# Top-8 experts: row weights through DRAM transfers in place of a TensorE product

### Which function is being tuned?

```python
probs = softmax(x @ gate_w)                       # 2048 x 32
w, sel = top_k(probs, 8); w = w / sum(w)          # weights of the chosen experts
# each expert takes at most C = 1024 tokens, in order
g, u = xg @ w_gate[e], xg @ w_up[e]               # 256 -> 96
y = (silu(g) * u) @ w_down[e]                     # 96 -> 256
out[token] += w_slot * y
x = x + out
```

### What was edited?

The 0/1 matrix and the product with it are gone. The 32 rows of weights (one copy, float32) are written to a DRAM scratch once per stage, and for each unit two transfers bring the rows of its one or two experts, broadcast over partitions, into a ring of four tiles; VectorE multiplies by that tile instead of by PSUM. The splits of the first two weight pieces move from the first block into the second, the cast of the choice to bf16 from VectorE to ScalarE, and the weight product of VectorE reads the comparison directly.

```diff
@@ first block, beside the layer norm
-                sp.wait_ge(s.rows_step, 16)
-                sp.dma_start(row_of[E:2 * E, :].bitcast(F32), row_of[0:E, :].bitcast(F32)).then_inc(s.rows_copied, 16)
-                sp.wait_ge(s.rows_copied, 16)
+                sp.wait_ge(s.even_in, 16)
+                sp.wait_ge(s.odd_in, 16)
...
-                step(nc.gpsimd.memset(row_of[:, :].bitcast(F32), 0.0))
-                step(nc.gpsimd.memset(weight_t[:, :].bitcast(F32), 0.0))
                 step(nc.gpsimd.tensor_copy(router_p[:, :, 0, :], router[:, :, :]))
-                rows = product[0:E, :, :].rearrange("p a n -> p (a n)")
...
-                for i in range(2):
-                    high, low = part_of(i)
-                    pool.wait_ge((s.even_in, s.odd_in)[i], 16)
-                    nc.gpsimd.tensor_copy(high, raw[:, i, :]).then_inc(s.piece_high, 1)
-                    pool.wait_ge(s.piece_high, i + 1)
-                    nc.gpsimd.tensor_tensor(low, raw[:, i, :], high, ALU.subtract)
@@ second block, transfers
+                def piece(i):
+                    sp.wait_ge(s.piece_ready, i - 1)
                     load_piece(sp, i, (s.even_in, s.odd_in)[i % 2])
+
+                def weight_rows(u):
+                    v, g, n, t = unit(u)
+                    first, inside = divmod((g * PER + t) * P, I)
+                    part = min(I - inside, P)
+                    if u >= RING:
+                        sp.wait_ge(s.product_ready, u - RING + 1)
+                    cols = slice(n * BANK, (n + 1) * BANK)
+                    sp.dma_start(rows[0:part, u % RING, :], w.rows[first, cols].partition_broadcast(part))\
+                        .then_inc(rows_in[u % RING], 16)
+                    sp.dma_start(rows[part:P, u % RING, :], w.rows[first + 1, cols].partition_broadcast(P - part))\
+                        .then_inc(rows_in[u % RING], 16)
+
+                for i in range(2, 6):
+                    piece(i)
+                sp.wait_ge(s.weight_copied, 4)
+                sp.dma_start(w.rows, weight_t[:, :]).then_inc(s.rows_out, 16)
+                sp.wait_ge(s.rows_out, 16)
+                for u in range(UNITS):
+                    weight_rows(u)
+                    v, g, n, t = unit(u)
+                    if g + 2 < GROUPS and n == 1 and t == 0:
+                        piece(3 * (g + 2))
+                        piece(3 * (g + 2) + 1)
+                    if 0 < g < GROUPS - 1 and n == 0 and t == PER - 1:
+                        piece(3 * (g + 1) + 2)
@@ second block, GpSimd
-                for i in range(2, 3 * GROUPS):
+                for i in range(3 * GROUPS):
@@ second block, TensorE
-                    if t == 0 and n == 0 and g > 0:
-                        pe.wait_ge(s.piece_ready, 3 * g)
+                    if t == 0 and n == 0:
+                        pe.wait_ge(s.piece_ready, 3 * g + 2)
...
-                    nc.tensor.matmul(psum[:, 4 + u % 2, :], row_of[:, (g * PER + t) * P:(g * PER + t + 1) * P],
-                                     weight_t[:, n * BANK:(n + 1) * BANK], start=True, stop=True).then_inc(s.spread, 1)
@@ second block, ScalarE
+                act.wait_ge(s.picked, 1)
+                nc.scalar.activation(chosen_b[:, :, :], chosen[:, :, :], ACT.Copy).then_inc(s.chosen_ready, 1)
@@ second block, VectorE
-                step(nc.vector.tensor_scalar(chosen[:, :, :], rest[:, :, :], 0.0, None, ALU.is_lt))
-                step.settle()
-                nc.vector.tensor_copy(chosen_b[:, :, :], chosen[:, :, :]).then_inc(s.chosen_ready, 1)
-                step(nc.vector.tensor_tensor(weight[:, :, :], prob[:, :, :], chosen[:, :, :], ALU.mult))
+                nc.vector.tensor_scalar(chosen[:, :, :], rest[:, :, :], 0.0, None, ALU.is_lt).then_inc(s.picked, 1)
+                step(nc.vector.scalar_tensor_tensor(out=weight[:, :, :], in0=rest[:, :, :], scalar=0.0, in1=prob[:, :, :],
+                                                    op0=ALU.is_lt, op1=ALU.mult))
...
-                for j in range(4):
-                    low = weight_t[E:2 * E, j * BANK:(j + 1) * BANK]
-                    dve.wait_ge(s.weight_high, j + 1)
-                    nc.vector.tensor_tensor(low, psum[E:2 * E, 4 + j, :], low, ALU.subtract)\
-                        .then_inc(s.weight_split, 1)
...
-                    dve.wait_ge(s.spread, u + 1)
...
-                    nc.vector.tensor_tensor(now, now, psum[:, 4 + u % 2, :], ALU.mult).then_inc(s.product_ready, 1)
+                    dve.wait_ge(rows_in[u % RING], 32 * (u // RING + 1))
+                    nc.vector.tensor_tensor(now, now, rows[:, u % RING, :], ALU.mult).then_inc(s.product_ready, 1)
```

More of the change, by code:

```diff
@@ L791, in experts_top8 @@
         weight = sb("weight", [P, TILES, E], F32)
-        weight_two = sb("weight_two", [P, TILES, 2, E], F32)
         raw = sb("raw", [P, 2, KD * GC], F32)
@@ L799, in experts_top8 @@
         silu = sb("silu", [P, 2, BANK], F32)
-        row_of = sb("row_of", [P, E * I], F32R)
-        weight_t = sb("weight_t", [P, TOKENS], F32R)
+        weight_t = sb("weight_t", [E, TOKENS], F32)
+        RING = 4
+        rows = sb("rows", [P, RING, BANK], F32)
         def load_piece(sp, i, sem):
@@ L830, in _ @@
                 step = Chain(pool, s.rows_step)
-                step(nc.gpsimd.memset(row_of[:, :].bitcast(F32), 0.0))
-                step(nc.gpsimd.memset(weight_t[:, :].bitcast(F32), 0.0))
                 step(nc.gpsimd.tensor_copy(router_p[:, :, 0, :], router[:, :, :]))
-                rows = product[0:E, :, :].rearrange("p a n -> p (a n)")
-                N = 2 * BANK
-                for r in range(3):
-                    step(nc.gpsimd.memset(rows, 1.0))
-                    step.settle()
[L839 to L850, removed]
-                for i in range(2):
-                    high, low = part_of(i)
-                    pool.wait_ge((s.even_in, s.odd_in)[i], 16)
-                    nc.gpsimd.tensor_copy(high, raw[:, i, :]).then_inc(s.piece_high, 1)
-                    pool.wait_ge(s.piece_high, i + 1)
-                    nc.gpsimd.tensor_tensor(low, raw[:, i, :], high, ALU.subtract)
+                step.settle()
+                step(nc.gpsimd.tensor_tensor(router_p[:, :, 1, :], router[:, :, :], router_p[:, :, 0, :], ALU.subtract))
+                step.settle()
         layer_norm(nc, sb, c, psum, x, normed, None, parts=tokens,
-                   aside=("router_in even_in odd_in piece_high rows_step rows_copied", first_pieces))
+                   aside=("router_in even_in odd_in rows_step", first_pieces))
         def unit(u):
@@ L864, in unit @@
             return v, g, n, t
-        with signals(nc, "even_in odd_in piece_high piece_ready dve_step logits_ready max_ready exp_ready "
-                         "chosen_ready count_ready weight_ready weight_turned weight_high weight_split up_ready "
-                         "silu_ready spread product_ready hidden_ready down_ready added") as s, nc.Block() as block:
+        with signals(nc, "even_in odd_in rows_out rows0 rows1 rows2 rows3 piece_high piece_ready dve_step logits_ready max_ready exp_ready "
+                         "picked chosen_ready count_ready weight_ready weight_turned weight_copied up_ready "
+                         "silu_ready product_ready hidden_ready down_ready added") as s, nc.Block() as block:
+            rows_in = (s.rows0, s.rows1, s.rows2, s.rows3)
@@ L869, in _ @@
             @block.sync
             def _(sp):
-                for i in range(2, 3 * GROUPS):
-                    if i >= 4:
-                        sp.wait_ge(s.piece_ready, i - 3)
+                def piece(i):
+                    sp.wait_ge(s.piece_ready, i - 1)
                     load_piece(sp, i, (s.even_in, s.odd_in)[i % 2])
+                def weight_rows(u):
[9 more added lines that the diff above has]
+                        .then_inc(rows_in[u % RING], 16)
@@ L879, in _ @@
             def _(pool):
-                for i in range(2, 3 * GROUPS):
+                for i in range(3 * GROUPS):
                     high, low = part_of(i)
-                    pool.wait_ge((s.even_in, s.odd_in)[i % 2], 16 * (i // 2))
+                    if i >= 2:
+                        pool.wait_ge((s.even_in, s.odd_in)[i % 2], 16 * (i // 2))
                     if i // 3 >= 2:
@@ L885, in _ @@
                     nc.gpsimd.tensor_copy(high, raw[:, i % 2, :]).then_inc(s.piece_high, 1)
-                    pool.wait_ge(s.piece_high, i - 1)
+                    pool.wait_ge(s.piece_high, i + 1)
                     nc.gpsimd.tensor_tensor(low, raw[:, i % 2, :], high, ALU.subtract).then_inc(s.piece_ready, 1)
@@ L926, in down @@
                     if t == 0 and n == 0:
-                        pe.wait_ge(s.piece_ready, 3 * g + 1)
+                        pe.wait_ge(s.piece_ready, 3 * g + 3)
                     pe.wait_ge(s.hidden_ready, u + 1)
@@ L950, in _ @@
                 mm.then_inc(s.count_ready, 1)
```

(26 more changed lines are left out.)

### What did one profiled run look like?

The page is one execution under the profiler, slowest core; times in us unless marked ns, Lnnn a source line. Parts: engine busy times, 40 slices in busy tenths (PEclk is TensorE's granted clock), DMA queues, the critical chain, the costliest instruction groups (busy, mean ns, idle before and its releaser), DMA issues. The chain is left out here.

```text
span 4417.0 us, 60221 instructions
## 1 busy us (share of the span) xinstructions
PE 3643.7 (82%) x23246; PEld 3064.2 (69%) x23246; DVE 2585.0 (59%) x4877; ACT 1492.8 (34%) x2734; POOL 1012.6 (23%) x714
## 2 busy tenths in 40 slices
PE   3899999999999999774555565886999969859998
PEld 3888888888888888662222454775888846548887
DVE  3566666666666666445767633443566655546665
ACT  2444445445444444333433332222111124421111
POOL 2122222222222221126767413004011020040100
PEclk7899999999999999886877786876999979969999
DMA  2000000000000000130000225541000043210000
GB/s 77 22 26 26 29 27 26 32 30 26 26 27 26 26 26 12 38 98 26 0 0 0 79 79 144 137 113 55 8 22 8 1 119 109 64 61 8 20 3 20
DMA packets 125467, 185.05 MB, mean 42 GB/s; under 512 B 47456, under 2 KB 93952, under 8 KB 121024
## 3 DMA queue, kind: packets, MB, share of 16 engines
q1 hardware_dynamic: 122112, 172.81, 13.4%
q0 software_dynamic: 3072, 8.39, 0.6%
HBM read 132.72 MB, written 47.14 MB: 41 GB/s over the span
## 5 line engine op out<-in xcount | busy, mean ns | idle before, releaser
L3592 DVE SCALAR_TENSOR_TENSOR conv<-psum,w_conv,conv 128x511 f32<-128x511 f32 (+2 forms) x576 | 424.5, 746 | 132.0 <-ACT conv L3479 118.4
L974 ACT ACTIVATE silu<-psum 128x512 f32<-128x512 f32 x192 | 114.8, 598 | 763.9 <-PE psum L911 763.9
L1208 PE MATMUL psum<-read,ident 128*128 128x512 f32 x256 | 176.8, 828 | 166.3 <-DVE read L1361 106.4
L1044 DVE TENSOR_TENSOR product<-silu,psum 128x512 f32<-128x512 f32 x192 | 131.8, 687 | 310.6 <-ACT silu L974 309.2
L1353 DVE TENSOR_TENSOR_SCAN state<-decay,drive 128x1024 f32<-128x1024 f32 x64 | 213.4, 3339 | 94.2 <-ACT decay L1273 87.4
L933 PE MATMUL psum<-downh,hiddenl 128*128 128x256 f32 x768 | 221.6, 289 | 25.0 <-DVE x L1034 16.4
L3479 ACT ACTIVATE conv<-psum,w_conv 128x512 f32<-128x512 f32 x192 | 130.9, 683 | 320.7 <-PE psum L3218 320.3
L3201 POOL TENSOR_TENSOR state<-state,gates 128x512 f32<-128x512 f32 x48 | 50.4, 1051 | 790.3 <-PE psum L3437 790.3
L1208 PEld LDWEIGHTS psum<-read,ident 128*128 128x128 f32 x256 | 59.3, 252 | 240.5 <-DVE read L1361 122.0
L1316 POOL TENSOR_TENSOR drive<-delta_x,b_row 128x1024 f32<-128x1024 f32 x64 | 200.2, 3133 | 90.4 <-ACT b_row L1257 89.9
L933 PE MATMUL psum<-downh,hiddenh 128*128 128x256 f32 x768 | 219.8, 286 | 0.0
(11 more groups left out here) (574 smaller groups left out, 10062.1 us busy)
## 6 DMA issues: line engine op xcount, KB each, us to landing
log_rows<-L_attn_a_rows SPq DMA_DIRECT2D x16, 1024.0 KB, 4.7
normed<-L_attn_a_rows SPq DMA_DIRECT2D x16, 1024.0 KB, 4.9
ks<-L_attn_a_stack_k SPq DMA_DIRECT2D x32, 448.0 KB, 7.0
raw<-L_ffn_experts SPq DMA_DIRECT2D x16, 768.0 KB, 4.5
L_attn_a_stack_k<-flat_k SPq DMA_DIRECT2D x24, 392.0 KB, 6.1
qs<-L_attn_a_stack_q SPq DMA_DIRECT2D x32, 280.0 KB, 5.8
qs<-L_attn_b_stack_q SPq DMA_DIRECT2D x32, 256.0 KB, 4.5
ks<-L_attn_b_stack_k SPq DMA_DIRECT2D x32, 256.0 KB, 4.9
```

The costliest lines, as they stand in the source:

```text
L974: nc.scalar.activation(silu[:, u % 2, :], psum[:, u % 2, :], ACT.Silu).then_inc(s.silu_ready, 1)
L1044: step(nc.vector.tensor_tensor(now, silu[:, u % 2, :], psum[:, 2 + u % 2, :], ALU.mult))
L1208: mm = nc.tensor.matmul(psum[:, y_bank(b, k), :], c.ident[:, :], read[:, g % 3, k * BANK:(k + 1) * BANK], start=(n == 0), stop=(n == N - 1))
L3592: ins = nc.vector.scalar_tensor_tensor(out=conv[:, h % 2, u, back:SEQ], in0=psum[:, unit_bank(h, u), 0:SEQ - back], scalar=w_conv[:, u % 3 ...
```

### What were the times without the change?

| what | value |
|---|---|
| median of 3 runs | 4402.95 us (4401.99 to 4451.68) |
| profiled execution | 4418.77 us, span 4417.0 us |
| busy share of the span: TensorE, VectorE, ScalarE, GpSimd | 82%, 59%, 34%, 23% |
| mean granted TensorE clock (share of full) | 0.882 |
| 3400 to 3500 us, first top-8 stage | TensorE 100.00 us busy, VectorE 61.79, ScalarE 13.15, clock 1.00 |
| 4300 to 4400 us, second top-8 stage | TensorE 100.00 us busy, VectorE 61.04, ScalarE 13.16, clock 1.00 |
| 3920 to 3930 us, before the router product | TensorE 0.74 us busy, VectorE 0.00, GpSimd 7.75, clock 0.50 |

### What was expected?

The prediction took TensorE to set the pace in both top-8 stages. From 4403 us it subtracted 37 for the units and 12 for the starts, giving 4354; it predicted 4352 us, range 4325 to 4382.

### What happened to the run time?

The kernel now needs 0.8% less time.

Median 4376.85 us against 4407.4 us before (20 executions of each), 30.6 us less; ratio 0.992, 95% interval 0.9895 to 0.9944, so 25 to 46 us less. Single executions of the kernel before lie between 4386.7 and 4451.7 us. The rest of the program, which no edit touches, moves too: outside the two top-8 stages it took 3375 to 3407 us in the eight traces (both kernels and six experiments), and 9 us more in the trace of the changed kernel than in that of the kernel before. So stretches of one stage are compared from here on. Where its code is the same, the layer norm block took 18.1 us and an ordinary unit 4.18 us in every trace; the stretch between the two varied by 4 us, as the experiments show.

A forecast was written before the change was run, and what follows sets the result against it.

The forecast's parts named there:

- The start: Start of each top-8 stage: earlier router product, less the new DRAM transfers, net gain 6 us per stage, 12 in all.
- TensorE paces the ordinary unit: In both top-8 stages the other engines wait for TensorE; removing the row-spreading product saves 0.23 us in nearly every unit.
- 80 of 96 units gain: Per stage, 16 units beginning a new accumulation gain nothing; 80 gain 0.23 us each, 18 us, 37 in all.
- a cost of the transfers in their landing time: Units: transfers should stay hidden; opposite case, VectorE waits 0.8 us more in 192 units, 4500 us; over 2% slower 0.04.
- the earlier end of GpSimd's work: First block of a stage: without row mask and two splits, the router product starts some 11 us earlier.
- the way through DRAM: Path to the first hidden rows: about 3.4 us to write, 2.3 us to read back, 6.5 us with issue.

### Why was the prediction right in direction and too large in size?

The measured gain comes from the pair that was forecast: a TensorE product less in every unit, and a shorter layer norm block. The medians differ by 31 us; in the two traces the top-8 stages lost 15.0 and 17.5 us. The main cause is the product. With one product put back per unit the units of the two stages took 444.7 and 445.5 us instead of 432.5 and 429.4; outside the units where the weight group changes that is 14.2 and 14.6 us. The start of the stage carries 9.4 and 8.7 us. Of the first gain 8.9 and 5.6 us were lost again at the changes of weight group, where GpSimd splits three new weight pieces into high and low parts and VectorE is held meanwhile.

The forecast was 4354 us by its sum, 4325 to 4382 us as its range. The measured 4376.85 us lies inside, near the upper end, and partly by luck: per stage the units gave 10 to 13 us less than forecast and the start 3 us more.

1. **TensorE paces the ordinary unit: right.** The product held it 0.23 us; the unit went from 4.41 to 4.18 us, and back to 4.41 with a product put back.

2. **"80 of 96 units gain": the count failed.** It took one unit per addition into x as paced by VectorE. Two are: 4.55 + 4.48 us before, 4.78 + 4.25 after, 9.03 both times. Two of the products with the 0/1 matrix lay beside VectorE's chain (two multiplications, cast, subtraction, addition, behind ScalarE's SiLU) and were free. So 64 units gain, 64 x 0.23 = 14.7 us per stage and not 18.4. With the splits of the later two weight groups left out the units took 411.2 and 411.7 us, 15.0 and 14.5 less than the 426.2 us estimated for the kernel before without its own holds.

3. **Left out: the new multiplication can be held by GpSimd.** The forecast looked for a cost of the transfers in their landing time and found it hidden, which was right: VectorE waited for the rows only once per stage, at the start. But the factor had moved from PSUM to SBUF, and the new order of the transfer queue also brings the third weight piece of a group later. The second multiplication, 0.69 us, then took up to 3.70 us at a split. The two changes of group in a stage cost 20.9 and 17.6 us over the pace of the units, in the kernel before 12.0, and without the later splits nothing. With the first product kept in PSUM and the piece asked for earlier, both, they cost 12.2 us, and the units took 425.2 us instead of 432.5 and 429.4, 13.0 less than before the change. Either edit alone left 17.7 to 19.4 us at the changes and units of 429.4 us or more: the hold only went to another instruction. So the two causes together account for 8.6 of the 8.9 us and for 5.4 of the 5.6. The shorter unit does not: with the product put back, units of 4.41 us, the changes still cost 18.8 and 19.2 us. In numbers, 14.7 less 8.9 and 5.6 leaves 5.8 and 9.1 us for the units; measured were 5.6 and 8.8.

   The loss is not VectorE's time alone. At the first change of the second stage TensorE waited 4.68 us for VectorE, the granted clock fell from 1.00 to 0.50 in the wait, and TensorE then needed 25.0 us busy for products that take it 21.1 us without the splits. The 3.2 us between the units of the two stages of the changed kernel is chance of this kind: at the second change, the units behind the late piece took 7.29 + 5.81 us in one stage and 4.63 + 5.10 in the other, where the split met other instructions and the clock behind it stayed at 1.00.

   The Trainium skill's page "SBUF — State Buffer", section "Who interferes with whom", says that a VectorE instruction with two SBUF inputs contends with a GpSimd instruction that reads SBUF, while one with at most one SBUF input, outside the two-port modes, does not. The traces of the multiplication agree: 783 ns on average and 3.70 us at the longest with both operands in SBUF, 691 ns on average and 692 at the longest with one in PSUM.

4. **The start: mechanism right, size low.** Forecast were some 11 us from the earlier end of GpSimd's work, less 5.2 net for the way through DRAM. The block shrank by 13.4 and 13.6 us, because VectorE's layer norm, too, is quicker beside an idle GpSimd (5.64 to 3.25 us for one line); the second block grew by 4.0 and 4.9 (the way through DRAM, forecast at 6.5 us, took 6.2 from the issue of the write to the first multiplication). Net 9.4 and 8.7 instead of 6. With the splits put back beside the layer norm the block took 24.7 and 23.9 us: about half of its gain is the matrix, half the splits. The second block is known less well: with the same code it took 40.3 to 44.2 us in different traces, at mean granted clocks of 0.69 to 0.62, so the net is good to about 4 us.

Per stage the sum was 18.4 + 6 = 24.5 us; it measured 5.6 + 9.4 = 15.0 and 8.8 + 8.7 = 17.5.

### What carries over to other kernels?

When work leaves the pacing engine, look for the stretches where another engine's chain was already longer, and count how many of the removed pieces lie inside each: there they were free. When an operand of a VectorE instruction moves from PSUM to SBUF, read what GpSimd does at that time; the instruction can now be held for a whole GpSimd instruction. PSUM is no cure for the rest of the chain: in the changed kernel the cast, which reads SBUF alone, was held as well, up to 3.58 us instead of 0.43. Moving the hold is not removing it: undoing one of two causes changed what the splits cost by anything from 1.8 us more to 3.1 us less per stage, undoing both took 8.6 and 5.4 us off. And count a hold of the pacing engine's supplier twice: the pacing engine waits, and may come out of the wait at a lower clock.

### What did the runs show of the hardware?

- A VectorE instruction on 128x16 values took 2.93 us instead of 0.17 beside a GpSimd subtraction: it ended with that subtraction (3894.83 + 2.93 and 3894.31 + 3.42 us), so it cost the rest of GpSimd's instruction and not its own size.
- Three splits of the same 128x1536 pieces held VectorE for 7.3 to 11.4 us, depending on which of its instructions they met.
- During a wait of 4.68 us for VectorE, in the changed kernel, TensorE's granted clock fell from 1.00 to 0.50 and read 0.50 from 4060.6 to 4067.3 us; the last unit of a stage, from its first down product to the last addition, took 3.01 us at 1.00 (kernel before) and 4.26 us at 0.60 (first product in PSUM and third piece earlier).
- A row of 2 KB broadcast to 96 partitions landed in 3.0 us at the median. Beside such transfers (66 GB/s, product put back) an ordinary unit took 4.41 us, as it did in the kernel before at 8 GB/s. At the start, the way through DRAM took 2.6 us from the issue of the write (3945.50) to that of the first read (3948.10), and 3.55 us from there to the first multiplication (3951.65).
